# The end of the first layer in a new order on VectorE and TensorE

## Chip, core and metric

The kernel runs on one core of a Trainium2 chip. A core has TensorE (PE, matrix products into PSUM), VectorE (DVE), ScalarE (ACT), GpSimd (POOL) and SyncE (SP, here the queue that issues the DMAs), each with an instruction stream of its own; they wait for one another by semaphores. The metric is the device time of one launch in microseconds (us); lower is better.

## What is computed

Two layers over x of 4 x 512 x 512. Each has a modulated attention and a modulated feed-forward part. The end of the first layer, its feed-forward part, is what this case is about:

```python
h = _layernorm(x, axis=-1) * (1 + cb) + sb
x = x + gb * _L0_ffn_ref(h, L0_ffn_weight, L0_ffn_bias, L0_ffn_centroids, L0_ffn_assignments)

def _L0_ffn_ref(input, weight, bias, centroids, assignments):
    x = input.reshape(-1, shape[-1])
    dots = jax.nn.softmax(x @ centroids.T / TEMPERATURE, axis=-1)
    hits = dots > THRESHOLD
    query_sel = jnp.any(hits, axis=1)
    cluster_sel = jnp.any(hits, axis=0)
    row_sel = cluster_sel[assignments]
    dense = x @ weight.T + bias
    out = jnp.where(query_sel[:, None] & row_sel[None, :], dense, jnp.zeros((), dense.dtype))
```

A column of the output counts if the cluster that it is assigned to was hit by any token of all four batches. So the last step for every token waits for the scores of the last batch. Then the second layer starts with `_layernorm(x) * (1 + ca) + sa`, an attention with 32 heads over 512 tokens (causal), and a gated feed-forward part.

## The kernel before, in words

The first layer is one block of five instruction streams, written out by hand: what stands in a stream is run in that order, and a wait holds up all that is behind it. Tokens lie on the 128 partitions; `X` holds 16 tiles of 128 x 512 float32, four per batch (TB = 4, B = 4), tile t of batch b is 4b + t.

For each batch b, in the order of the steps: `scores` and `outputs` (attention, VectorE), `update` (TensorE, products into PSUM) and `add_outputs` (L683, VectorE adds them to X; semaphore `x1_done` lets TensorE write the next), `statistics2`, `normal2` (VectorE), `turn(2, b)` (TensorE transposes), `modulated2` (ScalarE), the low halves by GpSimd (L385, semaphore `low2`, 128 x 512 each), `columns2` and `dots` (TensorE, scores against the 64 clusters), `cluster_logits` (L694), `clusters` (ScalarE, exponential), `cluster_hits` (L699 to L704: which tokens count, `qsel`, and the maximum per cluster, `top`). Beside it `linear(t)` makes the dense product of one tile: one bias product (L915) and 12 products (L918), drained from PSUM by ScalarE into `dense` (L487, semaphore `drained`).

`with_dense(b)` on VectorE then does two things for the four tiles of a batch: it gates (L711, `dense * qsel * gb_rows`, operands in SBUF) and adds (L715, `dense + X`, both in SBUF). After `cluster_hits(3)` comes the choice: `topc` (L791), transposed by TensorE (L1046), a maximum and a threshold (L793 to L795, giving `selb`), and a product with the one-hot assignments (L1049) that spreads the choice over all partitions (semaphore `chosen`). `select_rows(b)` (L801) copies `dense` to `X` where the column counts, with the mask in PSUM. SyncE stores each finished tile (L338).

For batches 0 and 1 the second layer's input is begun in the same block: `statistics` (L624 to L629), `root_2` (ScalarE, L591), `inverse_2` (L807, L808), `normal_2` (ScalarE, L596), `turn(3, i)` (TensorE, L121), `modulated_2` (ScalarE, L126, two writes per chunk), and the low parts by GpSimd (L391). The statistics of batches 2 and 3 are taken as well. The block's end is a barrier for all engines; the next block loads `wq_in` and starts the attention. `mods_finish(link, 1, ...)` makes the second layer's modulations on VectorE from what TensorE and ScalarE have left in `mod[1]`: ten operations on 128 x 16 (L93 to L98). On VectorE `link` makes the next operation wait for this one.

Of the kernel before, what the change touches and what calls it, by code (L numbers as in the profile page):

```python
# [26 lines left out]
MOD_SA, MOD_CA, MOD_GA, MOD_SB, MOD_CB, MOD_GB = range(6)  # L27


def adaln_two_blocks(nc, x, Wq, bq, Wk, bk, Wv, bv, ffn_w, ffn_b, cent, assign, c0, wmod0,  # L30
# [3 lines left out]
    TB = S // P  # L34
# [22 lines left out]
    with ctx:  # L57
# [130 lines left out]
        with l0:  # L188
# [112 lines left out]
            with nc.Block() as block:  # L301
# [93 lines left out]
                def _(act):  # L395
# [204 lines left out]
                    def modulated_2(i):  # L600
                        for c in range(DC):
                            k = chunk(3, i, c)
                            act.wait_ge(turned, k + 1)
                            modulate((hT2, hT1)[i][:, c, :], bank_of(k), 1, MOD_CA, MOD_SA, c, i)
                            modulate(hA[0][:, c, i * S:(i + 1) * S], bank_of(k), 1, MOD_CA, MOD_SA, c, i).then_inc(taken, 1)
# [9 lines left out]
                def _(dve):  # L615
# [64 lines left out]
                    def add_outputs(b):  # L680
                        for t in range(TB * b, TB * (b + 1)):
                            dve.wait_ge(upd_ps, t + 1)
                            nc.vector.tensor_tensor(X[:, t, :], X[:, t, :], ps[:, BANK_U + t % 2, :], ALU.add).then_inc(x1_done, 1)  # L683
# [22 lines left out]
                    def with_dense(b):  # L706

# [5 lines left out]
                        link(last)  # L713
                        for t in range(TB * b, TB * (b + 1)):
                            last = nc.vector.tensor_tensor(dense[:, t, :], dense[:, t, :], X[:, t, :], ALU.add)  # L715
# [53 lines left out]
                    cluster_hits(0)  # L769
                    add_outputs(2)  # L770
# [7 lines left out]
                    add_outputs(3)  # L778
# [3 lines left out]
                    dve.wait_ge(mods_sb, len(MODS))  # L782
                    mods_finish(link, 1, MOD_SA, 6, tmp_g)
                    dve.sem_inc(mods_done, 1)
                    cluster_hits(2)
                    with_dense(0)
                    with_dense(1)
                    cluster_logits(3)
                    with_dense(2)
# [6 lines left out]
                    with_dense(3)  # L796
# [15 lines left out]
                    statistics(mv_2, 0, TB, var_2)  # L812
                    select_rows(1)
                    inverse_2(0)
                    statistics(mv_2, TB, 2 * TB, var_2)
                    select_rows(2)
                    inverse_2(1)
# [4 lines left out]
                def _(pe):  # L822
# [221 lines left out]
                    linear(13)  # L1044
                    pe.wait_ge(chosen, TOP_FOUND)
                    nc.tensor.transpose(ps[0:NCL, BANK_M, 0:P], topc[:], ident[:]).then_inc(chosen, 1)  # L1046
                    linear(14)
# [1090 lines left out]
```

## Time and profile before

| | |
|---|---|
| median of 3 runs | 1975.85 us (1975.76 to 1978.67) |
| profiled execution | 1976.15 us |
| its span, first to last instruction | 1974.4 us |
| busy, TensorE | 1862.8 us (94%) |
| busy, VectorE | 1229.0 us (62%) |
| busy, ScalarE | 1133.1 us (57%) |
| busy, GpSimd | 457.4 us (23%) |
| mean granted TensorE clock | 0.973 |

The page divides the span into 40 slices of about 49 us. In the first four, TensorE is busy for 6, 8, 8 and 6 tenths; from the sixth on it is at 9 tenths nearly everywhere. These first four slices and part of the fifth are the first layer. A share of busy time over the whole span says little about it; it has to be read stretch by stretch.

How to read the rows: times are us from the span's start. A timeline row gives start, length, engine, line, operation, what it writes and reads, the number of instructions merged into the row, and in brackets how long the engine was idle before it and which engine's work ended that. PEclk is the granted TensorE clock as a share of 2.4 GHz; 0.50 is 1.2 GHz.

### The profile page before, as it was taken

How to read it: one execution, taken by the hardware profiler on the slowest of the kernel's cores; microseconds unless marked ns; L12 is line 12 of the kernel's file. 1: busy time of each engine (PE TensorE's matmuls, PEld its weight loads, DVE VectorE, ACT ScalarE, POOL GpSimd, SP SyncE). 2: the span in 40 equal slices, each digit the busy share in tenths (PEclk: the TensorE clock that was granted, in tenths of full speed). 3: DMA queues.
4: the chain of work that ended last, by engine and by line, in shares of the span. 5: the costliest groups of instructions: out<-in, count | busy, mean ns of one | idle time of the engine just before them, and what ended most of it. 6: DMA issues, size and time to landing. Idle time of an engine off the chain costs nothing. (4 is left out here: it accounts for less than half of the span.)

```text
span 1974.4 us, 30017 instructions
## 1 busy us (share of the span) xinstructions
PE 1862.8 (94%) x9227; PEld 1547.6 (78%) x9227; DVE 1229.0 (62%) x2966; ACT 1133.1 (57%) x2627; POOL 457.4 (23%) x461
## 2 busy tenths in 40 slices
PE   6886589999999999999999999999999958999999
PEld 3454478888888888888888888888888846888887
DVE  5577567667676766666676666666666646543434
ACT  5562566666676666666666666666666625433423
POOL 3121541423235031232412124031230211010010
PEclk8898699999999999999999999999999988999999
DMA  9100265564655545466564545545354455211010
GB/s 353 59 1 1 106 193 166 165 194 146 189 165 178 167 151 173 126 210 205 187 180 127 173 139 163 156 151 175 121 171 133 148 177 156 69 54 60 9 58 21
DMA packets 170379, 275.30 MB, mean 139 GB/s; under 512 B 18744, under 2 KB 111928, under 8 KB 170304
## 3 DMA queue, kind: packets, MB, share of 16 engines
q1 hardware_dynamic: 167760, 270.18, 44.5%
q10 hardware_dynamic: 2544, 4.19, 0.7%
q8 instruction: 38, 0.62, 0.1%
q14 instruction: 37, 0.30, 0.1%
HBM read 173.65 MB, written 100.66 MB: 139 GB/s over the span
## 5 line engine op out<-in xcount | busy, mean ns | idle before, releaser
L1702 DVE CUSTOM_DVE_ANT_0 ps<-ps,mask 128x512 f32<-128x512 f32 (+3 forms) x512 | 236.3, 524 | 337.8 <-PE ps L1428 337.8
L1389 PE MATMUL ps<-hA,wq 128*128 128x512 f32 x1536 | 385.9, 400 | 1.3 <-DVE qT L1687 0.8
L1461 PE MATMUL ps<-wo,oT 128*128 128x512 f32 x1536 | 369.9, 392 | 3.0 <-issue 1.6
L1594 ACT ACTIVATE pt<-pd 128x1280 fp32r<-128x1280 f32 x128 | 163.2, 1275 | 353.6 <-PE ps L1443 339.7
L1461 PEld LDWEIGHTS ps<-wo,oT 128*128 128x128 f32 x1536 | 285.8, 188 | 61.8 <-issue 1.8
L1389 PEld LDWEIGHTS ps<-hA,wq 128*128 128x128 f32 x1536 | 279.0, 188 | 58.2 <-issue 1.2
L1575 ACT ACTIVATE probs<-ps,nmax 128x512 f32<-128x512 f32 (+3 forms) x512 | 263.2, 533 | 46.6 <-DVE nmax L1702 46.5
L1443 PE MATMUL ps<-pt,V 128*128 128x512 f32 (+2 forms) x1152 | 253.5, 349 | 17.7 <-DVE pt L1726 17.7
L1583 ACT ACTIVATE probs<-probs,rinv 128x512 f32<-128x512 f32 (+3 forms) x512 | 246.2, 552 | 31.5 <-DVE rinv L1708 31.5
L1443 PEld LDWEIGHTS ps<-pt,V 128*128 128x128 f32 x1152 | 197.3, 191 | 45.2 <-issue 20.6
L1428 PE MATMUL ps<-kT,qT 128*128 128x512 f32 (+2 forms) x1152 | 224.7, 340 | 0.0
L1428 PEld LDWEIGHTS ps<-kT,qT 128*128 128x128 f32 x1152 | 198.3, 188 | 19.9
L1718 DVE STREAM_TRANSPOSE tp<-probs 128x384 f32<-128x384 f32 (+2 forms) x512 | 208.1, 444 | 3.4 <-DMA turned_blocks<-tp 1.8
L1726 DVE TENSOR_TENSOR pt<-pd,pt 128x1280 fp32r<-128x1280 f32 x128 | 194.2, 1517 | 4.7 <-ACT pt L1594 4.7
L2087 PE MATMUL ps<-hT,gw 128*128 128x512 f32 x448 | 116.3, 402 | 0.0
L2087 PE MATMUL ps<-hT,uw 128*128 128x512 f32 x448 | 113.8, 396 | 0.0
L1737 DVE TENSOR_TENSOR acc<-acc,ps 128x512 f32<-128x512 f32 x128 | 86.1, 673 | 40.8 <-PE ps L1461 38.3
L1575 ACT ACTIVATION_READ_ACCUMULATOR probs<-ps,nmax 128x1 f32 x512 | 107.8, 211 | 0.0
L2069 PE MATMUL ps<-dw,hd 128*128 128x512 f32 x448 | 103.4, 390 | 0.0
L1278 POOL CAST wo<-wo_in 128x512 fp32r<-128x512 f32 x64 | 58.3, 910 | 187.0 <-PE ps L1461 183.5
L2087 PEld LDWEIGHTS ps<-hT,uw 128*128 128x128 f32 x448 | 84.4, 188 | 20.7
L2087 PEld LDWEIGHTS ps<-hT,gw 128*128 128x128 f32 x448 | 84.1, 190 | 19.6
(215 smaller groups left out, 2556.2 us busy)
## 6 DMA issues: line engine op xcount, KB each, us to landing
turned_blocks<-tp SPq DMA_DIRECT2D x128, 640.0 KB, 2.9
pd<-turned_blocks SPq DMA_DIRECT2D x512, 160.0 KB, 3.2
wq_in<-in_L_attn_w_q_dram SPq DMA_DIRECT2D x16, 1024.0 KB, 6.4
wo_in<-in_L_attn_w_o_dram SPq DMA_DIRECT2D x16, 1024.0 KB, 6.9
wm<-in_L_wmod_dram SPq DMA_DIRECT2D x6, 2048.0 KB, 13.4
X<-in_L_attn_x_dram SPq DMA_DIRECT2D x4, 1024.0 KB, 11.1
wk_in<-in_L_attn_w_k_dram SPq DMA_DIRECT2D x16, 256.0 KB, 3.8
wv_in<-in_L_attn_w_v_dram SPq DMA_DIRECT2D x16, 256.0 KB, 4.2
```

Source lines behind the costliest of these rows:

```text
L1389: last = nc.tensor.matmul(ps[:, bank, :], w[i][:, c, cols], hT[k][:, c, b * S:(b + 1) * S], start=(c == 0 and n == 0), stop=(c == DC - 1 a ...
L1428: last = nc.tensor.matmul(dst, qT[x_][:, u % 2, (i - 1) * P:i * P], kT[y_][:, b, 0:KEYS[i]], start=(k == 0), stop=(k == 2))
L1443: last = nc.tensor.matmul(by_quadrant(ps[:, BANK_O, kt * P:]), V[x_][:, b, kt, :], blocks(pt[y_][:, :, first:end]), start=(n == 0 and k == ...
L1461: last = nc.tensor.matmul(ps[:, bank, :], oT[x_][:, b, h, r * P:(r + 1) * P], wo[y_][:, h, :], start=(h == 0 and n == 0), stop=(h == GQ - ...
L1575: nc.scalar.activation(pe_[:, PO[i]:PO[i] + KEYS[i]], ps[:, BANK_S + bank, col:col + KEYS[i]], ACT.Exp, bias=nmax[:, u % 2, i:i + 1], scal ...
L1583: nc.scalar.activation(v, v, ACT.Identity, scale=rinv[:, u % 2, i:i + 1]).then_inc(scaled, 1)
L1594: nc.scalar.activation(flat(pt[0][:]), flat(pd[:, u % 2]), ACT.Copy).then_inc(phi_done, 1)
L1702: nc.vector.tensor_tensor_reduce(out=v, in0=v, in1=mask[:, TB * P - KEYS[i]:], scale=-1.0, scalar=3e38, op0=ALU.add, op1=ALU.min, accum_ou ...
L1718: last = nc.vector.transpose(out=to[:, t:t + 3 * whole - 2:3], in_=p[:, 0:whole])
L1726: nc.vector.tensor_tensor(flat(pt[1][:]), flat(pd[:, u % 2]), flat(pt[0][:]).bitcast(F32), ALU.subtract).then_inc(plo_done, 1)
L2069: last = nc.tensor.matmul(ps[:, t, :], hd[h][:, j, t * P:(t + 1) * P], dw[:, j, :], start=(j == 0 and h == 0), stop=(j == FC - 1 and h == 1))
L2087: last = nc.tensor.matmul(ps[:, bank, :], w[:, c, j * P:(j + 1) * P], hT[h][:, c, :], start=(c == 0 and h == 0), stop=(c == DC - 1 and h = ...
```

## The change

`with_dense` is cut into `gate_dense` (the gate) and `add_rows` (the add), and the end of VectorE's stream is written in a new order. `linear(14)` moves ahead of the transposition of `topc` on TensorE. `mods_finish` of the second layer moves from before `cluster_hits(2)` to behind the first batch's statistics, and ScalarE's `modulated_2` gets a wait for it (`mods_done` of 4). Nothing is added or taken away in arithmetic.

```diff
                     def modulated_2(i):
+                        act.wait_ge(mods_done, 4)
...
-                    def with_dense(b):
-
+                    def gate_dense(b):
                         dve.wait_ge(rows_sb, 2 * B)
                         for t in range(TB * b, TB * (b + 1)):
                             dve.wait_ge(drained, t + 1)
                             last = nc.vector.scalar_tensor_tensor(dense[:, t, :], dense[:, t, :], qsel[:, t:t + 1], gb_rows[:, b, :],
                                                                   ALU.mult, ALU.mult)
                         link(last)
+
+                    def add_rows(b):
+
                         for t in range(TB * b, TB * (b + 1)):
                             last = nc.vector.tensor_tensor(dense[:, t, :], dense[:, t, :], X[:, t, :], ALU.add)
                         link(last)
...
                     cluster_hits(0)
+                    gate_dense(0)
                     add_outputs(2)
...
                     cluster_hits(1)
-                    add_outputs(3)
+                    add_outputs(3, range(2))
+                    add_rows(0)
+                    add_outputs(3, range(2, TB))
                     statistics2(3)
                     cluster_logits(2)
                     normal2(3)
-                    dve.wait_ge(mods_sb, len(MODS))
-                    mods_finish(link, 1, MOD_SA, 6, tmp_g)
-                    dve.sem_inc(mods_done, 1)
                     cluster_hits(2)
-                    with_dense(0)
-                    with_dense(1)
+                    gate_dense(1)
+                    add_rows(1)
                     cluster_logits(3)
-                    with_dense(2)
+                    gate_dense(2)
                     cluster_hits(3)
...
-                    with_dense(3)
+                    add_rows(2)
                     dve.wait_ge(chosen, ROWS_SPREAD)
...
                     select_rows(0)
                     statistics(mv_2, 0, TB, var_2)
+                    dve.wait_ge(mods_sb, len(MODS))
+                    mods_finish(link, 1, MOD_SA, 6, tmp_g)
+                    dve.sem_inc(mods_done, 1)
+                    inverse_2(0)
                     select_rows(1)
-                    inverse_2(0)
                     statistics(mv_2, TB, 2 * TB, var_2)
+                    gate_dense(3)
+                    inverse_2(1)
+                    add_rows(3)
                     select_rows(2)
-                    inverse_2(1)
                     select_rows(3)
                     statistics(mv_2, 2 * TB, NT, var_2)
...
                     linear(13)
+                    linear(14)
                     pe.wait_ge(chosen, TOP_FOUND)
                     nc.tensor.transpose(ps[0:NCL, BANK_M, 0:P], topc[:], ident[:]).then_inc(chosen, 1)
-                    linear(14)
                     pe.wait_ge(chosen, CLUSTERS_SELECTED)
```

VectorE around the last batch's scores, before (`top<-top,pr` is the end of `cluster_hits(2)`, `dense<-dense,qsel,gb_rows` a gate, `dense<-dense,X` an add, `cred<-ps` the start of `cluster_logits(3)`, `topc<-top` the choice):

```order
L704 TENSOR_TENSOR top<-top,pr 128x256
L711 SCALAR_TENSOR_TENSOR dense<-dense,qsel,gb_rows 128x512 x4
L715 TENSOR_TENSOR dense<-dense,X 128x512 x4
L711 SCALAR_TENSOR_TENSOR dense<-dense,qsel,gb_rows 128x512 x4
L715 TENSOR_TENSOR dense<-dense,X 128x512 x4
L694 TENSOR_REDUCE cred<-ps 128x4
L695 TENSOR_TENSOR lg<-ps,cred 128x256
L711 SCALAR_TENSOR_TENSOR dense<-dense,qsel,gb_rows 128x512 x4
L715 TENSOR_TENSOR dense<-dense,X 128x512 x4
L699 TENSOR_REDUCE cred<-lg 128x4
```

The same place in the changed kernel, whose lines are up to ten further down:

```order
L706 TENSOR_TENSOR top<-top,pr 128x256
L712 SCALAR_TENSOR_TENSOR dense<-dense,qsel,gb_rows 128x512 x4
L719 TENSOR_TENSOR dense<-dense,X 128x512 x4
L696 TENSOR_REDUCE cred<-ps 128x4
L697 TENSOR_TENSOR lg<-ps,cred 128x256
L712 SCALAR_TENSOR_TENSOR dense<-dense,qsel,gb_rows 128x512 x4
L701 TENSOR_REDUCE cred<-lg 128x4
```

One gate and add are gone from before the scores, and one add from between them and the hits.

VectorE behind the choice, before, from the end of `selb` to the second batch's statistics (`X<-ps,dense` is `select_rows`, `shift<-mv_5,rstd_6` the end of `inverse_2`):

```order
L795 TENSOR_SCALAR selb<-ones,topv 64x128
L711 SCALAR_TENSOR_TENSOR dense<-dense,qsel,gb_rows 128x512 x4
L715 TENSOR_TENSOR dense<-dense,X 128x512 x4
L801 COPY_PREDICATED X<-ps,dense 128x512 x4
L624 BN_STATS stats<-X 128x6 x4
L627 BN_AGGR mv_5<-stats 128x2 x4
L629 TENSOR_SCALAR mv_5<-mv_5 128x4
L801 COPY_PREDICATED X<-ps,dense 128x512 x4
L807 RECIPROCAL rstd_6<-rstd_6 128x4
L808 SCALAR_TENSOR_TENSOR shift<-mv_5,rstd_6 128x4
L624 BN_STATS stats<-X 128x6 x4
```

The same place in the changed kernel (`mod_4` and `tmp_g` are `mods_finish`):

```order
L799 TENSOR_SCALAR selb<-ones,topv 64x128
L719 TENSOR_TENSOR dense<-dense,X 128x512 x4
L805 COPY_PREDICATED X<-ps,dense 128x512 x4
L625 BN_STATS stats<-X 128x6 x4
L628 BN_AGGR mv_5<-stats 128x2 x4
L630 TENSOR_SCALAR mv_5<-mv_5 128x4
L93 TENSOR_SCALAR mod_4<-mod_4 128x16
L95 TENSOR_SCALAR tmp_g<-mod_4 128x16
L96 TENSOR_SCALAR tmp_g<-tmp_g 128x16
L97 SCALAR_TENSOR_TENSOR tmp_g<-mod_4 128x16
L98 SCALAR_TENSOR_TENSOR mod_4<-tmp_g 128x16
```

The gate of batch 3 has left this place. It stands further down now, in the stretch that ends VectorE's stream in this block:

```order
L812 SCALAR_TENSOR_TENSOR shift<-mv_5,rstd_6 128x4
L805 COPY_PREDICATED X<-ps,dense 128x512 x4
L625 BN_STATS stats<-X 128x6 x4
L628 BN_AGGR mv_5<-stats 128x2 x4
L630 TENSOR_SCALAR mv_5<-mv_5 128x4
L712 SCALAR_TENSOR_TENSOR dense<-dense,qsel,gb_rows 128x512 x4
L811 RECIPROCAL rstd_6<-rstd_6 128x4
L812 SCALAR_TENSOR_TENSOR shift<-mv_5,rstd_6 128x4
L719 TENSOR_TENSOR dense<-dense,X 128x512 x4
L805 COPY_PREDICATED X<-ps,dense 128x512 x8
L625 BN_STATS stats<-X 128x6 x8
```

Gate and add of batch 3 stand behind the second batch's statistics, around `inverse_2(1)`, and batches 2 and 3 are copied in one piece.

## Rows read from the trace of the kernel before

**Rows 1.** Stretches of the span: busy us (instructions) of PE, PEld, DVE, ACT, POOL, PEclk, DMA share, GB/s.

```profile
142.50:149.30 6.80, 6.80 (x17) 3.02 (x14) 3.29 (x6) 1.88 (x2) 0.00 (x0) 0.50 0.00 1
149.30:176.60 27.30, 22.40 (x113) 17.04 (x111) 25.40 (x52) 11.79 (x19) 5.73 (x4) 1.00 0.00 1
```

**Rows 2.** Timeline of TensorE: `dots(3)`, the transposition of `topc`, `linear(14)`, `linear(15)`.

```profile
167.66 1.00 PE L904 MATMUL ps<-same_half,colD 128*128 128x64 f32 x8
...
182.11 0.42 PE L1046 MATMUL ps<-ident,topc 128*64 128x128 f32 x1 [10.41 <-DVE topc L791]
182.19 0.78 PE L915 MATMUL ps<-bias_p,ones_p 128*128 128x512 f32 x1
182.76 4.81 PE L918 MATMUL ps<-wT,hP 128*128 128x512 f32 x12
...
188.56 0.50 PE L915 MATMUL ps<-bias_p,ones_p 128*128 128x512 f32 x1
188.89 2.91 PE L918 MATMUL ps<-wT,hP 128*128 128x512 f32 x12
```

**Rows 3.** Timelines of ScalarE (first `modulated_2`) and GpSimd (its last four low parts).

```profile
208.49 0.78 ACT L126 ACTIVATE hT<-ps,mod 128x512 f32<-128x512 f32 x1 [0.94 <-PE ps L121]
...
219.48 5.28 POOL L391 TENSOR_TENSOR hA<-hT,hA 128x512 fp32r<-128x512 f32 x4 [4.17 <-ACT hA L126]
```

**Rows 4.** Timeline of VectorE from the modulations to the end of the choice.

```profile
154.72 0.17 DVE L93 TENSOR_SCALAR mod<-mod 128x16 f32<-128x16 f32 x1
...
156.93 0.42 DVE L699 TENSOR_REDUCE cred<-lg 128x4 f32<-128x256 f32 x1 [0.16 <-DVE mod L98]
...
173.13 0.42 DVE L694 TENSOR_REDUCE cred<-ps 128x4 f32<-128x256 f32 x1
...
173.93 2.73 DVE L711 SCALAR_TENSOR_TENSOR dense<-dense,qsel,gb_rows 128x512 f32<-128x512 f32 x4
...
179.23 0.42 DVE L699 TENSOR_REDUCE cred<-lg 128x4 f32<-128x256 f32 x1
...
183.27 1.40 DVE L711 SCALAR_TENSOR_TENSOR dense<-dense,qsel,gb_rows 128x512 f32<-128x512 f32 x2
```

**Rows 5.** Timelines of VectorE (two gates of four tiles) and GpSimd (two low parts).

```profile
160.46 4.79 DVE L711 SCALAR_TENSOR_TENSOR dense<-dense,qsel,gb_rows 128x512 f32<-128x512 f32 x4
...
167.82 2.74 DVE L711 SCALAR_TENSOR_TENSOR dense<-dense,qsel,gb_rows 128x512 f32<-128x512 f32 x4
...
161.03 3.02 POOL L385 TENSOR_TENSOR hP<-hT,hP 128x512 fp32r<-128x512 f32 x2 [1.09 <-ACT hP L126]
```

**Rows 6.** Timeline of VectorE, the adds of batch 2 and the last of batch 3.

```profile
119.05 1.29 DVE L683 TENSOR_TENSOR X<-X,ps 128x512 f32<-128x512 f32 x2 [4.36 <-PE ps L889]
121.90 1.28 DVE L683 TENSOR_TENSOR X<-X,ps 128x512 f32<-128x512 f32 x2 [1.57 <-PE ps L889]
...
146.56 1.29 DVE L683 TENSOR_TENSOR X<-X,ps 128x512 f32<-128x512 f32 x2 [3.48 <-PE ps L889]
```

**Rows 7.** Timelines of ScalarE (the drain of tile 3) and GpSimd beside it.

```profile
118.98 0.62 ACT L487 ACTIVATE dense<-ps 128x512 f32<-128x512 f32 x1
...
119.18 1.28 POOL L385 TENSOR_TENSOR hP<-hT,hP 128x512 fp32r<-128x512 f32 x1 [0.24 <-ACT hP L126]
```

**Rows 8.** Timeline of VectorE from the first row copy to the block's end.

```profile
195.78 2.54 DVE L801 COPY_PREDICATED X<-ps,dense 128x512 f32<-128x512 int32 x4
...
201.36 2.53 DVE L801 COPY_PREDICATED X<-ps,dense 128x512 f32<-128x512 int32 x4
...
207.21 2.56 DVE L801 COPY_PREDICATED X<-ps,dense 128x512 f32<-128x512 int32 x4
...
210.09 2.60 DVE L801 COPY_PREDICATED X<-ps,dense 128x512 f32<-128x512 int32 x4
212.72 4.85 DVE L624 BATCH_NORM_STATS2 stats<-X 128x6 f32<-128x512 f32 x8
...
218.28 0.17 DVE L629 TENSOR_SCALAR mv<-mv 128x8 f32<-128x8 f32 x1
```

More of the change, by code:

```diff
@@ L678, in outputs, with add_outputs @@
                         nc.vector.tensor_tensor(o_t[:, :, 0:E0], by_tile(2), by_tile(1), ALU.mult).then_inc(o_done, 1)
-                    def add_outputs(b):
-                        for t in range(TB * b, TB * (b + 1)):
+                    def add_outputs(b, tiles=range(TB)):
+                        for r in tiles:
+                            t = TB * b + r
                             dve.wait_ge(upd_ps, t + 1)
```

## The prediction

> **What bounds the kernel now.** I read the busy shares of the stretches first, then the timelines of VectorE, TensorE, ScalarE and GpSimd between 110 and 232 us. The change touches only the end of the first layer, in the block that ends at about 225 us. What follows (attention and feed-forward of the second layer) starts behind the end of that block and keeps its instructions, so the question is by how much that block ends sooner.
>
> From 149.3 to 176.6 us VectorE is busy for 25.4 of 27.3 us, TensorE for 22.4 [rows 1]. TensorE then stands for 10.41 us in front of the transposition of `topc` (L1046), which waits for VectorE [rows 2]. From `dots(3)` on the block is one chain paced by VectorE: scores, gating, choice of the clusters, copy of the chosen rows, statistics; only then do ScalarE and GpSimd make the next layer's input, and GpSimd ends the block at 219.48 + 5.28 = 224.76 us [rows 3].
>
> **Up to the choice.** In the old order VectorE takes up the last batch's scores (L694) at 173.13 us [rows 4], though TensorE has ended `dots(3)` at 167.66 + 1.00 = 168.66 [rows 2]: 4.5 us late. Ahead of them in VectorE's queue stand ten small operations for the modulations (154.72 to 156.93, 2.21 us) [rows 4] and two whole batches of gating and adding. The new order takes the 2.21 us and all of batch 0 out of this place, and batch 2's add from behind the scores. A gate of four tiles takes 2.76 us (2.74 and the end of its chain) [rows 5]; gate and add of batch 2 take 179.23 - 173.93 = 5.30 [rows 4], so an add takes 2.54.
>
> Where the moved work goes. `gate_dense(0)` stands ahead of `add_outputs(2)`, in a gap of 4.36 us that ends at 119.05 [rows 6]: room for 2.76 us. But its fourth tile waits for ScalarE's drain, which ends at 118.98 + 0.62 = 119.60, and GpSimd works from 119.18 to 120.46 [rows 7]. The fourth gate so ends between 120.3 and 121.1, and behind it are queued the adds of L683, for which TensorE waits with its next two updates. The old wait of 1.57 us between the two pairs of adds [rows 6] absorbs some of it. Cost: 0 to 1.3 us; I take 0.7, the middle, as both the late drain and GpSimd's operation lie there in the rows. `add_rows(0)`, 2.54 us, fits into the 3.48 us in which VectorE waits for the second pair of updates of batch 3 [rows 6]: nothing; without that cover it would cost its 2.54.
>
> `cluster_hits(2)` now starts at 154.7 + 0.7 = 155.4. With some 2.2 us for it, 2.76 and 2.54 for batch 1, and up to 4.1 us of collisions with GpSimd (below), VectorE is through at 167.0. It then waits for TensorE until 168.66 + 0.7 = 169.4: the new bound, with 2.4 us of slack covering batch 1. From there: scores 0.80 (173.13 to 173.93), `gate_dense(2)` 2.76, and from the hits to the end of `selb` 183.27 - 179.23 = 4.04 [rows 4], in all 7.6, so 177.0 us in place of 183.3. `linear(14)` now stands ahead of the transposition on TensorE. A linear is 0.50 + 2.91 less an overlap of 0.17, 3.2 us [rows 2]; `linear(13)` and `linear(14)` run from about 169.2 to 175.6, and `topc` is there 2.88 us (179.23 to 182.11) behind the gate's end at 173.0, at 175.8: it hides, with 0.2 us to spare. The one-hot product hides behind the 2.54 us of `add_rows(2)`.
>
> **From the choice to ScalarE.** Ahead of the first row copy stands only `add_rows(2)`; gate and add of batch 3, which waited for `linear(15)` and held the copies until 195.78 [rows 8], are moved behind. First copy: 177.0 + 2.54 = 179.5, 16.2 us sooner. Copy and statistics of a batch take 201.36 - 195.78 = 5.58 us [rows 8]: 185.1. Then the modulations, 2.21: 187.3; `inverse_2(0)`, 0.27 (207.21 - 201.36 less 5.58): 187.6. ScalarE normalises batch 0 from there. But `root_2(1)` stands ahead of `modulated_2(0)` in ScalarE's queue and waits for the statistics of batch 1, now 5.58 us behind: 193.2. `modulated_2(0)` so starts at about 193.5 in place of 208.49 [rows 3], 15.0 us sooner and not 16.6. From that start to GpSimd's end it was 224.76 - 208.49 = 16.27 us: 209.8 us. The new wait for `mods_done` is met at 187.4 and costs nothing; queued behind it is only what waits for 193.2 anyway.
>
> **VectorE's own tail.** From 193.2: gate 3 2.76, inverse 0.27, add 3 2.54, copy 2 2.6, copy 3 2.63 (210.09 to 212.72), statistics of two batches 5.73 (212.72 to 218.45) [rows 8], in all 16.5: 209.7 us, level with GpSimd. Now the two meet: GpSimd makes its four low parts of batch 0 from 195.0 on, while VectorE gates and adds. What that costs stands in [rows 5]: four gates take 4.79 us with two GpSimd operations in the way, 2.74 without, 1.03 us for each. Nothing of the kind shows in the row copies: 2.60 us for four with GpSimd at work, 2.54 without [rows 8]. Four GpSimd operations against the last gate, the inverse and the first adds make 4 x 1.03 = 4.1 us. VectorE ends at 209.7 + 4.1 = 213.8 and takes GpSimd's place as the last. Bounds: no collision, 209.8; five waits of a whole GpSimd operation of 1.28 us [rows 7], 216.1. I take four at the measured price, since [rows 5] has these very gates. GpSimd's own delay is harmless there, as ScalarE first normalises batch 1.
>
> The Trainium skill (SBUF — State Buffer, section "SBUF: two separate sides") has these two engines share a pair of ports by an exclusive lock, held for a whole instruction, against VectorE operations with two SBUF inputs. The trace agrees: four gates became 2.05 us longer by two GpSimd operations, and row copies, with their mask in PSUM, kept their time. By its wording each costs a whole GpSimd operation, 4 x 1.28 = 5.1 us, and the block would end at 214.8.
>
> **Sum.** The block ends at 213.8 in place of 224.76: 11.0 us sooner. The profiled execution took 1976.15 us (span 1974.4 and 1.75 around it), the median of the three is 1975.85. 1976.15 - 11.0 = 1965.2 us, 0.5% faster. Nothing behind the block should give this back: the stores of the rows are issued along with the copies, the last some 5 us ahead of the end.
>
> **Rivals.**
> 1. The collisions don't happen, or fall on GpSimd alone. Both engines end at 209.8, 15.0 us sooner: 1961.2 us. For it: the first three gates of the tail are over at 195.3, as GpSimd begins. Against it: five operations of VectorE with two SBUF inputs are left, and lie in the 6 us in which GpSimd works.
> 2. The choice comes late. At the low clock a linear takes 0.78 + 4.81 in place of 0.50 + 2.91 us [rows 2], 2.2 more, and `linear(14)` has 0.2 us to spare; `gate_dense(0)` may cost its 1.3; GpSimd's low parts of batch 3, held up by gates of batch 1, may hold up `linear(12)` by up to 1 us. 2 to 4 us lost, 1967 to 1969.5. Against it: TensorE had the full clock and work all the way from 149.3 to 176.6 us [rows 1].
> 3. TensorE's clock falls early. From 142.5 to 149.3 it was at half, 1.2 GHz [rows 1], and `add_rows(0)` and the late updates fall into just that stretch. If it stays there until the choice, linears 9 to 12 cost 4 x 2.2 = 8.8 us more, `linear(13)` and `linear(14)` take 10.8 where VectorE needs 6.4 from the scores to `topc`, 4.4 more, and score products and transpositions add about 2: 15.2 us later, 1980.4 us, slower than before. It decides from five of these six products on; with two or three the gain shrinks to 4 to 7 us. Against it: at 149.3 the clock came back with the products running, and now they run on for longer.
> 4. The change doesn't do what it says: batch 0's gate fills no gap, since its last tile waits, and passes 1.3 us on whole in place of 0.7. That alone gives 1965.8, inside the forecast.
>
> **How the numbers follow.** Forecast with rival 4 (1963.5 to 1967) 0.57; rival 1 0.15; rival 2 0.20; rival 3 in part, inside the old time's 0.2%, 0.05; rival 3 whole 0.03. The range takes the forecast and rivals 1 and 2, with half a microsecond beyond 1961.2: 1960.8 to 1969.5. Faster by over 0.2% (4 us, about what a measurement of this kernel can tell from no change) 0.92, within 0.2% 0.05, slower 0.03.
>
> **What would show it.** Right: batch 3's scores start on VectorE at 169.4 behind a wait for TensorE; the first row copy near 179.5; `modulated_2(0)` near 193.5 behind a wait for the statistics; the last gate and the first adds of batch 3 stretched to some 1.7 us; VectorE's statistics the last work of the block, at 213.8, 4 us behind GpSimd. Wrong: GpSimd last; gates and adds of batch 3 at 0.7 us each; linears 9 to 14 at 5 us each; or an attention part that is longer from its first product to its last than before.

## The result, and the profile after

| | median, us | lowest to highest | runs |
|---|---|---|---|
| changed kernel | 1971.62 | 1965.13 to 1974.65 | 8 |
| kernel before, beside it | 1979.24 | 1975.76 to 1982.87 | 8 |

The ratio is 0.9957, with a 95% interval of 0.9941 to 0.9972: 0.43% faster, about 8.5 us. Forecast were 1965.2 us and a range up to 1969.5. The measured median lies 6.4 us above the forecast and 2.1 us beyond the range. The 6.4 come from two sides: the base was 3.1 us too low (1979.24 in place of 1976.15), and the medians are 7.6 us apart in place of 11.0.

The profiled execution of the changed kernel took 1968.19 us, its span 1966.5. The stretches of [rows 1], now:

```profile
142.50:149.30 6.80, 6.80 (x31) 4.00 (x28) 5.86 (x13) 1.88 (x2) 0.00 (x0) 0.91 0.00 0
149.30:176.60 27.30, 25.57 (x120) 18.80 (x119) 23.78 (x44) 12.50 (x20) 6.24 (x4) 1.00 0.00 1
```

TensorE does more of its work between 149.3 and 176.6 us, 25.57 us in place of 22.40, at the full clock. The higher clock of the first stretch (0.91 in place of 0.50) is no gain of the change: the time at half clock was about 3.4 us long here and 6.8 before, and it is 3.4 in two of four profiles of the kernel before. What that did to the comparison is said behind the runs. The timeline of VectorE answers to [rows 4] to [rows 6] and [rows 8]. The program's end of `cluster_hits(0)` lies at 112.37 us here and at 114.69 in the profile before, although nothing ahead of it was changed. So steps are compared by their distance from that end (h0 from here on).

```profile
112.41 2.08 DVE L712 SCALAR_TENSOR_TENSOR dense<-dense,qsel,gb_rows 128x512 f32<-128x512 f32 x3
...
117.31 1.38 DVE L712 SCALAR_TENSOR_TENSOR dense<-dense,qsel,gb_rows 128x512 f32<-128x512 f32 x1 [2.83 <-ACT dense L487]
118.72 1.28 DVE L685 TENSOR_TENSOR X<-X,ps 128x512 f32<-128x512 f32 x2
120.68 1.28 DVE L685 TENSOR_TENSOR X<-X,ps 128x512 f32<-128x512 f32 x2 [0.68 <-PE ps L898]
...
141.79 2.49 DVE L719 TENSOR_TENSOR dense<-dense,X 128x512 f32<-128x512 f32 x4
145.15 1.29 DVE L685 TENSOR_TENSOR X<-X,ps 128x512 f32<-128x512 f32 x2 [0.87 <-PE ps L898]
...
154.53 5.91 DVE L712 SCALAR_TENSOR_TENSOR dense<-dense,qsel,gb_rows 128x512 f32<-128x512 f32 x4
160.47 3.45 DVE L719 TENSOR_TENSOR dense<-dense,X 128x512 f32<-128x512 f32 x4
166.34 0.43 DVE L696 TENSOR_REDUCE cred<-ps 128x4 f32<-128x256 f32 x1 [2.41 <-PE ps L913]
...
172.15 0.59 DVE L795 TENSOR_REDUCE topc<-top 128x64 f32<-128x256 f32 x1
...
173.83 2.48 DVE L719 TENSOR_TENSOR dense<-dense,X 128x512 f32<-128x512 f32 x4
176.34 2.57 DVE L805 COPY_PREDICATED X<-ps,dense 128x512 f32<-128x512 int32 x4
...
184.45 2.54 DVE L805 COPY_PREDICATED X<-ps,dense 128x512 f32<-128x512 int32 x4
...
190.04 3.75 DVE L712 SCALAR_TENSOR_TENSOR dense<-dense,qsel,gb_rows 128x512 f32<-128x512 f32 x4
...
194.04 0.89 DVE L812 SCALAR_TENSOR_TENSOR shift<-mv,rstd 128x4 f32<-128x4 f32 x1
194.86 4.63 DVE L719 TENSOR_TENSOR dense<-dense,X 128x512 f32<-128x512 f32 x4
199.52 5.20 DVE L805 COPY_PREDICATED X<-ps,dense 128x512 f32<-128x512 int32 x8
204.75 4.84 DVE L625 BATCH_NORM_STATS2 stats<-X 128x6 f32<-128x512 f32 x8
...
210.31 0.17 DVE L630 TENSOR_SCALAR mv<-mv 128x8 f32<-128x8 f32 x1
```

The scores (166.34) now wait 2.41 us for TensorE. The first row copy follows 2.51 us behind the first add of batch 2. The gate, the shift and the adds of batch 3 (190.04 to 199.49) are the stretched ones. VectorE's last statistic, 210.31 + 0.17 = 210.48 us, ends the block. On TensorE, ScalarE and GpSimd, beside [rows 2] and [rows 3]:

```profile
165.23 1.00 PE L913 MATMUL ps<-same_half,colD 128*128 128x64 f32 x8
...
172.79 0.30 PE L1056 MATMUL ps<-ident,topc 128*64 128x128 f32 x1 [0.57 <-DVE topc L795]
```

```profile
190.15 0.20 ACT L591 ACTIVATE rstd<-mv 128x4 f32<-128x4 f32 x1 [2.66 <-DVE mv L630]
190.27 0.76 ACT L126 ACTIVATE hT<-ps,mod 128x512 f32<-128x512 f32 x1
```

```profile
191.78 6.56 POOL L391 TENSOR_TENSOR hA<-hT,hA 128x512 fp32r<-128x512 f32 x4 [30.20 <-ACT hA L126]
201.30 5.28 POOL L391 TENSOR_TENSOR hA<-hT,hA 128x512 fp32r<-128x512 f32 x4 [2.97 <-ACT hA L126]
```

The transposition of `topc` waits 0.57 us where it waited 10.41. ScalarE's `root_2(1)` (L591) waits for VectorE's statistics, and `modulated_2(0)` (L126) stands right behind it. GpSimd takes 6.56 us for four low parts while VectorE gates and adds, 5.28 otherwise, and is through at 206.58.

What lies behind the block, from its end to the last instruction, first of the kernel before, then of the changed one:

```profile
224.76:1974.40 1749.64, 1705.54 (x8440) 1445.55 (x8440) 1078.38 (x2661) 1017.53 (x2440) 408.01 (x402) 0.99 0.47 143
```

```profile
210.48:1966.50 1756.02, 1708.76 (x8440) 1447.66 (x8440) 1081.49 (x2661) 1017.48 (x2440) 406.92 (x402) 0.99 0.47 143
```

The same 8440 products took 6.4 us longer in this one pair. The block itself took 110.07 us from h0 before and 98.11 after, 12.0 less; h0 came 2.3 us sooner: 12.0 + 2.3 - 6.4 = 7.9 us between the spans, as measured. The questions for the runs were whether the parts of the block are what the prediction says, and whether the 6.4 us belong to the change.

### The profile page after: what moved, and what is told of

Read it like the earlier page. It is cut to its first block and busy times, and to the rows that moved or that the text cites. A ratio compares the mean times of both kernels' runs of the same rounds, so it can differ in the third digit from the quotient of the medians.

```text
span 1966.5 us, 30019 instructions
## 1 busy us (share of the span) xinstructions
PE 1860.8 (95%) x9227; PEld 1547.1 (79%) x9227; DVE 1237.1 (63%) x2966; ACT 1133.1 (58%) x2627; POOL 458.0 (23%) x461
## 5 line engine op out<-in xcount | busy, mean ns | idle before, releaser
L1398 PE MATMUL ps<-hA,wk 128*128 128x512 f32 x384 | 95.1, 398 | 9.1 <-POOL wk L1282 9.1
## 6 DMA issues: line engine op xcount, KB each, us to landing
wm<-in_L_wmod_dram SPq DMA_DIRECT2D x6, 2048.0 KB, 13.1
X<-in_L_attn_x_dram SPq DMA_DIRECT2D x4, 1024.0 KB, 11.2
```

The source lines that it names most:

```text
L1398: last = nc.tensor.matmul(ps[:, bank, :], w[i][:, c, cols], hT[k][:, c, b * S:(b + 1) * S], start=(c == 0 and n == 0), stop=(c == DC - 1 a ...
```

## The experiments

Each kernel's profile is read from h0 on; "the part behind" is from the block's end to the span's end.

**Repeats.** The kernel before, three more times (one execution each: 1983.48, 1977.82, 1979.73 us), and the changed kernel twice more, each timed over several:

> The kernel before once more, for one more profile of it. Question: in the two profiles at hand the block of the first layer ends 14.3 us sooner with the change (224.75 to 210.48 us), but the span is only 7.9 us shorter, so the part behind the block is 6.4 us longer (1749.7 to 1756.0 us). Theory A (execution): the part behind the block varies by several us from one execution to the next in either kernel; this one then has a part that is not tied to 1749.7 us, anywhere from 1749 to 1757, and its first 100 us differ by a us or two too. Theory B (the change causes it): the part behind the block is again 1749.7 us, within 1 us, and the total 1975 to 1977 us.

> The kernel before a third time, for the spread of the parts. Theory A: the part behind the block is 1749 to 1757 us and the moment at which TensorE's clock comes back near the end of the attention (5.2 and 5.4 us after the last pt of VectorE in the first two profiles of this kernel, 9.8 to 11.2 in the four of the changed family) can fall in either group. Theory B (the change lengthens what follows): again about 5.3, and a part behind the block below 1753.5 us.

> The kernel before a fourth time, one look, for the part behind the block: 1749.7, 1753.5 and 1753.3 us so far. By timing or code it stays below that of the changed kernel (1751.1 to 1756.0); by chance it falls anywhere in 1749 to 1756.

> The changed kernel once more. Theory A: the part behind the block lies anywhere from 1749 to 1757 us, not tied to 1756.0. Theory B: it is 1756 us, within 1 us. Both: the stretch that the change touches, from the end of cluster_hits(0) to the end of the block, is 98.1 us, within 0.5 (before: 110.1). Ratio to the kernel before 0.994 to 0.9965.

> The changed kernel a third time, for the interval. Block after cluster_hits(0) 98.1 us, within 0.2, if the clock keeps its full level up to the choice. By the block alone the change would be worth 11.8 us, a ratio of 0.9940; by the two comparisons so far 8.1 to 8.5 us, 0.9957 to 0.9959. If the rest is chance of the executions, this comparison can fall on either side of 0.995; if something behind the block gives 3 us back every time, it stays near 0.9958.

Ratios of the changed kernel: 0.9959 (0.9946 to 0.9973) and 0.9954 (0.9938 to 0.9971), medians 1968.80 and 1967.91 beside 1977.75 and 1979.31. From h0, us:

| | before, 4 profiles | after, 3 profiles |
|---|---|---|
| end of `dots(3)` | 52.69, 52.69, 53.85, 53.97 | 53.86 to 53.89 |
| scores of batch 3 | 57.16 to 58.44 | 53.97 to 53.99 |
| first row copy | 80.18 to 81.28 | 63.98 to 64.00 |
| `modulated_2(0)` | 92.89 to 93.99 | 77.90 to 77.94 |
| block's end | 109.15 to 110.26, mean 109.7 | 98.11 to 98.15, mean 98.1 |
| part behind | 1749.7, 1753.5, 1753.3, 1750.3, mean 1751.7 | 1756.0, 1751.1, 1755.5, mean 1754.2 |

On the mean the block gains 11.6 us. The 6.4 us behind it do not come back whole: the two kernels' parts behind overlap and scatter by 4 to 5 us each, and 2.5 us are left between their means. One place of that shows in TensorE's timeline, the output products at the end of the attention, in the first profile of before, the third of before and that of the changed kernel:

```profile
1604.89 11.19 PE L1461 MATMUL ps<-wo,oT 128*128 128x512 f32 x48 [1.41 <-DVE oT L1732]
```

```profile
1604.62 13.01 PE L1461 MATMUL ps<-wo,oT 128*128 128x512 f32 x48 [1.41 <-DVE oT L1732]
```

```profile
1593.34 13.28 PE L1470 MATMUL ps<-wo,oT 128*128 128x512 f32 x48 [1.41 <-DVE oT L1741]
```

The stretch of 7.8 us around their beginning, in the first and the last of these three profiles (the last figure but two is the granted clock, 0.89 and 0.50):

```profile
1601.60:1609.40 7.80, 6.39 (x28) 5.31 (x27) 1.38 (x2) 4.17 (x7) 0.67 (x1) 0.89 0.01 2
```

```profile
1590.00:1597.80 7.80, 6.39 (x19) 5.13 (x19) 0.69 (x1) 4.16 (x7) 0.00 (x0) 0.50 0.01 2
```

The clock is at half where the products begin, and comes back early or late among them. The first two rows of products are one and the same kernel, 1.8 us apart. So the changed order is not needed for the long form. But it is the common one with it. The products took 11.2 us in three of the four profiles of before and in the run with the gaps alone (below), and 13.0 in the fourth; they took 13.3 us in all three profiles of the changed kernel, 12.6 to 13.1 in seven of the nine profiles of its variants below, and 11.2 in the other two.

Of the 2.5 us between the means of the part behind, 1.6 lie in these 48 products (11.6 and 13.3 us on the mean), 0.7 in what follows them to the end of the span (358.35 and 359.08) and 0.2 in the attention ahead of them.

The end of `dots(3)` was 52.7 us behind h0 in the two profiles of before with the short stretch at the half clock (3.4 us, some 28 us behind h0) and 53.9 in the two with the long one (6.8 us). All three profiles of the changed kernel had the short stretch, and still ended it at 53.9. In like clock, then, the change made TensorE 1.2 us later. Where that begins is seen in its second pair of updates of batch 2, for which it did not wait before (the first row below, of the changed kernel; the second is `dots(3)` in the second profile of before, whose h0 is 119.06):

```profile
119.55 1.63 PE L898 MATMUL ps<-G,oT__83 16*128 16x512 f32 x4 [1.06 <-DVE X L685]
```

```profile
170.75 1.00 PE L904 MATMUL ps<-same_half,colD 128*128 128x64 f32 x8
```

**Only the gaps.** Before, with batch 0's gate and add moved into the gaps and nothing else; one execution.

```diff
                     cluster_hits(0)
+                    gate_dense(0)
                     add_outputs(2)
...
-                    add_outputs(3)
+                    add_outputs(3, range(2))
+                    add_rows(0)
+                    add_outputs(3, range(2, TB))
...
-                    with_dense(0)
                     with_dense(1)
```

> The kernel before with only the first part of the change: batch 0's gate ahead of add_outputs(2) and its add between the two pairs of add_outputs(3). If the queue ahead of the last scores is what it relieves: 4.8 + 2.5 us leave that queue, the collisions move to batch 1's gate (about 2.05 us, so 5.3 net), and the scores start 3 to 5 us sooner, at 53.5 to 55.5 us after cluster_hits(0) in place of 58.4, the choice and the block's end by 3 to 5 us. If TensorE bounds the scores already: less than 1 us.

```profile
157.96 4.79 DVE L711 SCALAR_TENSOR_TENSOR dense<-dense,qsel,gb_rows 128x512 f32<-128x512 f32 x4
...
166.25 0.42 DVE L695 TENSOR_REDUCE cred<-ps 128x4 f32<-128x256 f32 x1 [0.97 <-PE ps L913]
```

The scores stand at 53.96, where the whole change has them, behind a wait for TensorE of 0.97 us: the gaps alone reach that bound, and the other edits ahead of the scores only add slack to it. The block ends at 106.13, 3.6 us below the mean of before, and 3.1 below its two profiles with the short stretch at the half clock, which this run has too. The collisions of GpSimd with batch 0's gate fall on batch 1's instead (4.79 us). Time: 1970.79 us.

**The place of `linear(14)`.** The changed kernel with it behind the transposition again; one execution.

```diff
-                    linear(14)
                     pe.wait_ge(chosen, TOP_FOUND)
                     nc.tensor.transpose(ps[0:NCL, BANK_M, 0:P], topc[:], ident[:]).then_inc(chosen, 1)
+                    linear(14)
```

> The changed kernel with linear(14) back behind the transposition of topc. The one-hot product then waits for linear(14), which starts with the transposition done: it ends 3.2 us later, 1.1 us of product behind that, and the first copy starts 0.8 to 1.2 us later than in the changed kernel (63.98), about 65.0, and all behind it, if TensorE keeps its full clock; with the clock at half there, 3 us later.

```profile
172.54 0.30 PE L1055 MATMUL ps<-ident,topc 128*64 128x128 f32 x1 [3.51 <-DVE topc L795]
...
175.75 1.12 PE L1058 MATMUL ps<-asg,selb 64*128 64x512 f32 x2
```

TensorE waits 3.51 us for `topc`, and the one-hot product then starts 2.0 us later, behind `linear(14)` (63.63 us behind h0 in place of 61.60). The adds of batch 2 hide a part of that: the first copy comes 0.88 us later, at 64.86, and the block ends at 99.01. The move is worth 0.9 us.

**The place of batch 3's gate and add.** The changed kernel with both ahead of the first copy again; one execution.

```diff
                     add_rows(2)
+                    gate_dense(3)
+                    add_rows(3)
                     dve.wait_ge(chosen, ROWS_SPREAD)
...
-                    gate_dense(3)
                     inverse_2(1)
-                    add_rows(3)
```

> The changed kernel with gate and add of batch 3 back ahead of the first row copy. The last gate then waits for linear(15) and its drain: gate to about 79.7 and add to 82.2 us in place of the copy's start, counted from the first copy's 63.98: first copy at about 69.9 us after cluster_hits(0), 5.9 later. Behind it VectorE's tail is 9.1 us shorter (no gate, no add, no collisions), so GpSimd is the last again, 30.2 us behind the first copy as in the changed kernel, and the block ends at 100.1, 2.0 us later than the changed kernel's 98.1. If instead the copies are what the block hangs on and VectorE's tail is not: 5.9 us later, 104.

```profile
176.06 3.82 PE L927 MATMUL ps<-wT,hP 128*128 128x512 f32 x12
```

```profile
180.55 0.75 DVE L712 SCALAR_TENSOR_TENSOR dense<-dense,qsel,gb_rows 128x512 f32<-128x512 f32 x1 [2.09 <-ACT dense L487]
181.34 2.50 DVE L719 TENSOR_TENSOR dense<-dense,X 128x512 f32<-128x512 f32 x4
183.87 2.54 DVE L807 COPY_PREDICATED X<-ps,dense 128x512 f32<-128x512 int32 x4
```

The last gate waits for `linear(15)`, the first copy comes at 71.52, 7.5 us later, and GpSimd ends the block at 101.71. So the block ends 3.6 us later than with the change: 7.5 us at the first copy, less the 3.9 by which VectorE's tail, with its collisions, outlasts GpSimd in the changed kernel. The copy was expected at 69.9. The 1.6 us beyond that are TensorE's clock, which was at half for some 3.4 us here: the one-hot product took 1.54 us, the bias product 0.79 and `linear(15)` 3.82, where the first profile of the changed kernel has 1.12, 0.50 and 2.90. Two of the three profiles of the changed kernel have that stretch too, where it delays nothing. The edit is worth 3.6 us with it and about 2.0 without, and the 2.0 is what was expected.

The three parts that were run by themselves (the gaps 3.6, `linear(14)` 0.9, batch 3 2.0 to 3.6) add up to 6.5 to 8.1 of the 11.6 us. The rest, of which the later add of batch 2 is one part, was not run alone.

**The collisions.** GpSimd's low parts of batch 0 replaced by fills, with nothing read; one execution. What this kernel leaves out is the subtraction.

```diff
+                            if i == 0:
+                                nc.gpsimd.memset(hA[1][:, c, i * S:(i + 1) * S].bitcast(F32), 0.0).then_inc(low_2, 1)
+                                continue
```

> The changed kernel, in which GpSimd fills the low parts of the first batch with zeros in place of the subtraction (this part of the computation is left out), an operation that writes SBUF and reads none of it. If VectorE is held up by GpSimd operations that read SBUF: gate 3 takes 2.7 us in place of 3.75, the shift 0.16 in place of 0.89, add 3 2.5 in place of 4.63, and VectorE ends 3.9 us sooner against cluster_hits(0), level with GpSimd. If any GpSimd operation holds it up, also a write: each of the four fills of about 0.5 us costs up to 0.5 us, and VectorE ends only about 2 us sooner. If GpSimd has nothing to do with it: nothing changes.

```profile
192.20 2.74 DVE L715 SCALAR_TENSOR_TENSOR dense<-dense,qsel,gb_rows 128x512 f32<-128x512 f32 x4
...
195.19 0.16 DVE L815 SCALAR_TENSOR_TENSOR shift<-mv,rstd 128x4 f32<-128x4 f32 x1
195.27 2.49 DVE L722 TENSOR_TENSOR dense<-dense,X 128x512 f32<-128x512 f32 x4
```

```profile
193.91 0.53 POOL L392 MEMSET hA<- 128x512 f32 x1 [30.18 <-ACT hA L126]
195.25 0.53 POOL L392 MEMSET hA<- 128x512 f32 x1 [0.81 <-ACT hA L126]
```

The stretches are gone: 3.75, 0.89 and 4.63 us are 2.74, 0.16 and 2.49. VectorE ends at 94.24, level with GpSimd (94.22), 3.9 us sooner. The first fill lies beside the gate, the second and third beside the shift and the adds, the fourth beside the copies; at 0.53 us each they hold up nothing. So it is the subtractions, which read SBUF, that stretch VectorE, 1.0 us for each of the four, and not any operation of GpSimd that writes there.

**Two improvements.** `mods_finish` in the wait of 2.41 us ahead of the scores; then also batch 3's gate and add behind the copy and statistics of batch 2, where GpSimd is between its batches. First each alone, then both.

```diff
                     add_rows(1)
+                    dve.wait_ge(mods_sb, len(MODS))
+                    mods_finish(link, 1, MOD_SA, 6, tmp_g)
+                    dve.sem_inc(mods_done, 1)
                     cluster_logits(3)
...
-                    dve.wait_ge(mods_sb, len(MODS))
-                    mods_finish(link, 1, MOD_SA, 6, tmp_g)
-                    dve.sem_inc(mods_done, 1)
                     inverse_2(0)
```

```diff
-                    gate_dense(3)
+                    select_rows(2)
                     inverse_2(1)
+                    statistics(mv_2, 2 * TB, 3 * TB, var_2)
+                    gate_dense(3)
                     add_rows(3)
-                    select_rows(2)
                     select_rows(3)
-                    statistics(mv_2, 2 * TB, NT, var_2)
+                    statistics(mv_2, 3 * TB, NT, var_2)
```

> The changed kernel with the second layer's ten modulation operations moved from behind the first statistics into the wait of VectorE in front of the last batch's scores (2.41 us idle in the changed kernel). If that wait is slack set by TensorE: the scores start where they did (53.97 us after cluster_hits(0)), first copy to the start of modulated_2(0) shrinks by 1.7 to 2.2 us (13.9 to about 12), and the block ends 1.7 to 2.2 us sooner counted from the first copy (34.1 to about 32.1). If the wait is in truth VectorE's own (queue, PSUM), the scores start 2.2 us later and nothing is gained.

The scores stay at 53.89 and the block ends at 96.21, 1.9 us sooner; 1966.46 us.

> The changed kernel with VectorE's tail in another order: copy and statistics of batch 2 stand ahead of the last gate and add, which then meet fewer of GpSimd's operations. If the collisions of VectorE and GpSimd make the tail late: the four low parts of batch 0 go back from 6.56 us to about 5.3, the last gate and add take 1 to 2 us more than 2.73 + 2.48 and not 3.2 us more, VectorE ends 1.5 to 3.5 us sooner against cluster_hits(0), and GpSimd and VectorE end within 2 us of one another. If gate and add are slow for another reason (they follow one another too closely, or their addresses): they stay at 3.75 and 4.63 us and the block ends where it did. Total: 1.5 to 3.5 us below the changed kernel by the first, the same by the second.

```profile
200.66 1.18 DVE L630 TENSOR_SCALAR mv<-mv 128x4 f32<-128x4 f32 x1
201.76 2.73 DVE L712 SCALAR_TENSOR_TENSOR dense<-dense,qsel,gb_rows 128x512 f32<-128x512 f32 x4
204.52 3.57 DVE L719 TENSOR_TENSOR dense<-dense,X 128x512 f32<-128x512 f32 x4
```

```profile
123.65 4.50 PE L928 MATMUL ps<-wT,hP 128*128 128x512 f32 x12
...
149.37 3.97 PE L928 MATMUL ps<-wT,hP 128*128 128x512 f32 x12
```

From the first copy to the block's end it took 32.71 us in place of 34.13, 1.4 less: the gate is free, a small operation (L630) and one add still wait. That is a little less than the 1.5 us at least that were expected. In this profile TensorE had the half clock twice ahead of the scores: for about 3.4 us from some 10 us behind h0, and for 6.8 us from 30.2 on, as a stretch of it shows (0.56):

```profile
144.00:151.00 7.00, 7.00 (x19) 2.85 (x18) 5.71 (x10) 1.88 (x2) 0.00 (x0) 0.56 0.00 1
```

A linear in each took 4.50 and 3.97 us in place of 2.91, the scores came at 56.54, 2.6 us late, about half of it from either stretch, and the block ended at 99.26. Without them it would end at 63.98 + 32.71 = 96.7. The ratio is 0.9949 (0.9931 to 0.9968), not told apart from the changed kernel's: 10.1 us gained, where such a block gains 13.0.

> The changed kernel with the modulations in the gap and the tail of late_gate3 (copy and statistics of batch 2 ahead of the last gate and add). From the first copy to the end of the block 34.1 less 1.9 less 1.4 = 30.8 us; whole block after cluster_hits(0) 94.8 us in place of 98.1, given the same clock. Total 3 us below the changed kernel, 1965 to 1967 us median, ratio to before 0.993 to 0.995. Theory A (the part behind the block varies by execution): behind the block 1749 to 1757 us.

> The version with the modulations in the gap and the last gate behind batch 2's statistics once more: block 94.8 us after cluster_hits(0), ratio to before 0.991 to 0.9945, that is 2 to 4 us below the changed kernel.

The block ends at 94.82 and 94.78 us, 14.9 below before and 3.3 below the change. Ratios to before 0.9932 (0.991 to 0.9954) and 0.9921 (0.9899 to 0.9944), medians 1963.77 and 1965.16 us: 13 to 16 us faster than before, with the lowest medians of all the kernels timed more than once.

**Delaying the block's end.** The changed kernel with 19 extra statistics at VectorE's end, so that its block ends as late as that of before.

```diff
                     statistics(mv_2, 2 * TB, NT, var_2)
+                    for n in (NT, 3):
+                        for t in range(n):
+                            last = nc.vector.bn_stats(stats[:, t, :], X[:, t, :])
+                        link(last)
```

> The changed kernel with 19 more statistics of finished tiles at the very end of VectorE's stream in this block (extra work, about 11.5 us), so that the block ends at about the same moment as in the kernel before: 109.6 us after cluster_hits(0). Three readings of why three comparisons gave 8 to 9 us where the block gives 11.8. Timing: what follows the block is some 2.7 us longer when the block ends sooner; the delayed kernel then equals the kernel before, ratio 0.9995 to 1.0005. Code: the changed kernel has a longer part behind the block whatever the moment; the delayed one is then 2 to 3 us slower than before, 1.001 to 1.0015. Chance of few executions: the same numbers as code, but the part behind the block then scatters like in both kernels, 1749.7 to 1756 us.

> The same kernel as in the run before it, for a second profile and more executions, with the same expectations: by timing TensorE's clock comes back about 5 us after the attention's last pt, as in three of four profiles whose block ends as late, by chance at 5 or at 10 us in either.

```profile
213.40 0.17 DVE L630 TENSOR_SCALAR mv<-mv 128x8 f32<-128x8 f32 x1
213.48 11.50 DVE L831 BATCH_NORM_STATS2 stats<-X 128x6 f32<-128x512 f32 x19
```

Ratios to before 0.9997 (0.998 to 1.0014) and 0.9999 (0.9983 to 1.0015). The block ends at 109.52 us in the second profile and at 112.35 in the first, where TensorE had the half clock for 10.2 us from some 27.5 us behind h0 and the scores came at 56.80. The output products at the end of the attention are long in both, 12.60 and 12.77 us, so a later end of the block does not bring the short form back. The whole time, with some 3 us of uncertainty in each ratio, is that of before. This is what the reading expected by which the rest gets longer when the block ends sooner (0.9995 to 1.0005); the other two expected 1.001 to 1.0015, and the intervals, which end at 1.0014 and 1.0015, do not exclude that.

## Why the prediction missed its range

**The block came close, in part by luck.** Forecast was its end at 213.8 - 114.69 = 99.1 us behind h0; measured are 98.1. Forecast were 11.0 us saved; measured are 11.6 on the mean, and 12.0 against the profile that the prediction was made from. Its steps:

- *`gate_dense(0)` costs 0.7 us, up to 1.3.* It cost 1.2: too small a term. Its fourth tile waited 2.83 us for the drain and ended at 118.69, so the adds behind it came 2.0 and 1.1 us later than before (from h0: 6.35 and 8.31 us, before 4.36 and 7.21), TensorE waited 1.06 us for them, and `dots(3)` ended 53.9 us behind h0 in place of the 52.7 of before in like clock. That the scores still came 0.7 us earlier than forecast (53.97, forecast 169.4 - 114.69 = 54.7) is luck: the profile that the forecast started from had the half clock for 6.8 us, which made `dots(3)` 1.3 us later than the short form does, and the changed kernel's profiles had it for 3.4. Every later step up to `modulated_2(0)` is 0.7 to 0.9 us early by the same two errors. Rival 4, the gate's cost passed on nearly whole, is what happened; its price is inside the forecast, as it said.
- *`add_rows(0)` costs nothing.* Right: 2.49 us, and still 0.87 us of waiting behind it.
- *Batch 1 lies inside the slack; 2.4 us wait for TensorE.* Right: 2.41 us. Gate and add of batch 1 took 5.91 and 3.45 us, 4.1 above the undisturbed 2.74 and 2.49, the upper figure of the forecast.
- *The choice.* First copy forecast at 64.8, measured 63.98. TensorE had stood for 0.57 us when it could take up the transposition of `topc`, so `linear(14)` was through; the move is worth 0.9 us in the run that undid it. With 0.2 us to spare in the forecast this was a close call that held.
- *`modulated_2(0)` waits behind `root_2(1)` for batch 1's statistics.* Right: forecast 78.8, measured 77.90, with 2.66 us of waiting for L630.
- *Four collisions, 4.1 us, VectorE last.* Right: 1.01 + 0.73 + 2.14 = 3.9 us on gate, shift and adds, all gone with fills in place of the low parts. VectorE ended 3.9 us behind GpSimd. By the wording of the Trainium skill (SBUF — State Buffer, "SBUF: two separate sides"), as the prediction took it, each collision would have cost the whole 1.28 us, 5.1 in all; the measurement decides for 1.0. The same section of the Trainium skill limits the lock to GpSimd operations that read SBUF, and the fills agree: the gate beside the first of them kept its 2.74 us, the adds beside the next two their 2.49.

**The rivals.** Rival 1 (no collisions, GpSimd and VectorE level) did not occur, and the fills made just that state: both at 94.2 us. Rival 2, a late choice, did not occur in the changed kernel's three profiles; in that of the late gate and in one of the delayed kernel it did, 2.6 and 2.8 us from more time at the half clock. The kernel before has 6.8 us of it in two of its four profiles, whose block ends 1.0 us later than in the other two. Between profiles with the short stretch the block gains 11.1 us (109.2 less 98.1). Rival 3 is out: the granted clock was 1.00 from 149.3 to 176.6 us. The last sign of being wrong that the prediction named, a longer attention part, did show: its last 48 products took 1.6 us longer on the mean.

**The step that failed** is the sum: "1976.15 - 11.0 = 1965.2 us", with "nothing behind the block should give this back". Two things were wrong in it.

First, the base. The three runs shown, 1975.85 us in the median, lay at the low end. The eight that they are part of have a median of 1979.24, and beside later runs the kernel before had medians of 1977.75, 1979.31, 1977.01 and 1979.69, with single executions from 1972.22 to 1985.53. Three values within 3 us of one another did not show a scatter of 13. That alone is 3.1 of the 6.4 us, and more than the 2.1 by which the range was missed. Against the right base the forecast of 11.0 us saved gives 1968.2 us.

Second, the gain. The whole time fell by 8.5, 8.1 and 9.1 us in the three comparisons, each known to about 3 us, and the block by 11.6. Some 3 us are missing between them. The profiles show where 2.5 of them lie: that much longer is the part behind, on the mean of three profiles against four, 1.6 us of it in the output products of the attention, where TensorE's clock came back late in all three of the changed kernel and in one of four of before, and 0.7 in what follows. "Nothing behind the block should give this back" failed there. Why the clock came back late more often with the changed order is not shown. It is not bound to that order, as the third profile of before has the long form, nor to the sooner end of the block, as both profiles of the delayed kernel have it; with so few profiles chance is not ruled out.

The other kernels do not settle it. The delayed kernel is level with before. The one with the late gate gained 10.1 us for a block's 13.0, some 3 missing again; those with both improvements gained 13.4 and 15.6 us where their block gained 14.9, with nothing missing. Each of these has 3 us or more of uncertainty. Over the ten profiles of the changed kernel and of its variants that are not delayed the part behind is 1753.4 us on the mean, 1.7 above before, and a late choice as in rival 2 can take something too.

The range was too narrow for that reason: its bounds were made of the unknown costs in the block alone, and the scatter of the base, of the stages ahead (h0) and of everything behind, some 3 us to either side, was not in it.

## What to carry to other kernels

Compare steps by their distance from a fixed event ahead of the change, not from the span's start: here that took out a scatter of up to 7 us (h0 lies between 112.1 and 119.1 us) and let 0.9 us be read from one profile. Then compare the granted clock of the same stretch too: here a half-clock stretch that was 3.4 us shorter hid the 1.2 us that the change cost, and one of 3.4 us more made an edit worth 2.0 us look like 3.6. Before a gain of half a per cent is taken off the shown time, ask how far single executions of the same program lie apart, and put that into the range. When work is moved into a wait, the next question is what runs on the engine that shares memory with it: the move of batch 3's gate and add freed 5.9 us (7.5 at the half clock) and met 3.9 us of collisions, and moving it once more by one batch, with the modulations in the wait of 2.41 us, gave 3.3 us.

## What the runs showed of the hardware that was not expected

- Write-only fills of GpSimd (128x512, 0.53 us) beside a gate with SBUF operands cost VectorE nothing, while reading operations of 1.28 us cost it 1.0 us each.
- Small operations wait as well: L630, with one tensor operand, on 128x4 took 1.18 us with a low part running beside it and 0.17 otherwise; the shift (L812) on 128x4 0.89 and 0.16. The row copies and statistics were not stretched (2.54 and 4.84 us as before).
- Stretches at the half clock, some 27 to 30 us behind h0, were 3.4 or 6.8 us long in the four profiles of one program (before), and once 10.2 in the delayed kernel. With 6.8 us `dots(3)` ended 1.2 to 1.3 us later than with 3.4 in before; the one of 10.2 us moved the scores by 2.8.
